# Relative position term by rotating the queries on chip, in place of a skewed trip through DRAM

## The diff under test

The place code is made of sine and cosine pairs, so a code at place (255 - i) + j is the code at j rotated by an angle that depends on i only. The query of each head is spread over the 128 code channels with `w_pos`, once straight and once with the channels of each pair exchanged (`u_ps`, contraction over 32 rows), multiplied with the cosines and signed sines of its own place on VectorE (`turned`), and the two halves are added on GpSimd (`aq`). Products of `aq` with fixed codes give the relative term in place, without a skew. For the core's own 128 keys both cases (j <= i and j >= i + 2) are computed and combined by a mask multiply and a predicated copy; for the other 128 keys only one case applies and the products are accumulated in PSUM onto the query-key product, with zero codes for the case that does not apply. Keys are rolled by core on the host so that the own tokens come first, which removes the selection multiplies. The query-key product now contracts over 32 rows (no zero padding). The positions multiply, the copies of `pos` and `qp`, the DRAM tensor and its 16 DMAs are gone; transposes of the first four heads are copied in pairs.

```diff
@@ gpsimd
-            nc.gpsimd.memset(qs[:], 0.0).then_inc(qs_zeroed, 1)
+            nc.gpsimd.memset(s1[:, :, OWN:], 0.0).then_inc(s1_zeroed, 1)
...
+            nc.gpsimd.tensor_tensor(res[:], x1[:, 0], bias1[:], ALU.add).then_inc(res_ready, 1)
+            for hd in range(HEADS):
+                pool.wait_ge(turned_ready, hd + 1)
+                nc.gpsimd.tensor_tensor(aq[:, hd], turned[:, hd, 0], turned[:, hd, 1], ALU.add).then_inc(aq_ready, 1)
@@ sync
-            for step, hd in ((span_out, 0), (span_out, 1), (span_out, 2), (span_out, 3), (span_out, 4), (skew, 0),
...
@@ vector
+            for hd in range(HEADS):
+                dve.wait_ge(u_full, hd + 1)
+                nc.vector.tensor_tensor(turned[:, hd].rearrange("p k t -> p (k t)"), u_ps[hd],
+                                        b_sb[:, B_TURN:B_TURN + 2 * NEXT], ALU.mult).then_inc(turned_ready, 1)
...
+            def l1_relative(pair):
+                dve.wait_ge(rel_full, pair + 1)
+                nc.vector.tensor_tensor(s1[:, 2 * pair:2 * pair + 2, 0:OWN], rel_ps[pair][:, 0], low, ALU.mult).then_inc(low_ready, 1)
+                dve.wait_ge(low_ready, pair + 1)
+                nc.vector.copy_predicated(s1[:, 2 * pair:2 * pair + 2, 1:NEXT], high, rel_ps[pair][:, 1]).then_inc(rel_ready, 1)
             def l1_scores(hd):
-                dve.wait_ge(skew_in[hd], 16)
-                dve.wait_ge(qk1_full, QK_BEFORE[hd])
+                dve.wait_ge(rel_ready, hd // 2 + 1)
+                dve.wait_ge(off_full, hd + 1)
...
+            for pair in range(PAIRS):
+                l1_relative(pair)
+                l1_scores(2 * pair)
+                l1_scores(2 * pair + 1)
+            for n in range(2, len(TURNS)):
+                l1_turn(n)
@@ tensor
-            positions(0, 0)
-            positions(0, 1).then_inc(pos_full, 1)
-            positions(1, 0)
-            positions(1, 1).then_inc(pos_full, 1)
...
+            def spread_queries(heads):
                 for kind in range(2):
+                    for hd in heads:
+                        g, rows = hd // IN_SET, head_rows(hd)
+                        w = B_POS + (kind * SETS + g) * P
+                        last = mm(u_ps[hd][:, kind * NEXT:(kind + 1) * NEXT], b_sb[rows, w:w + P], qs[rows, g])
+                        if kind:
+                            last.then_inc(u_full, 1)
+            pe.wait_ge(qs_dve, 1)
+            spread_queries((0, 1, 2, 3))
+            pe.wait_ge(qs_act, 1)
+            spread_queries((4, 5, 6))
+            pe.wait_ge(turned_ready, 1)
+            spread_queries((7,))
+            pe.wait_ge(k1_ready[0], 1)
+            keys(1)
+
+            def relative(pair):
+                pe.wait_ge(aq_ready, 2 * pair + 2)
+                if pair >= 2:
+                    pe.wait_ge(rel_ready, pair - 1)
+                for n in range(2):
+                    hd = 2 * pair + n
+                    mm(rel_ps[pair][:, 0, n], aq[:, hd, 0:OWN], b_sb[:, B_SAME:B_SAME + OWN])
+                    last = mm(rel_ps[pair][:, 1, n], aq[:, hd, 1:NEXT], b_sb[:, B_WRAP:B_WRAP + OWN])
+                last.then_inc(rel_full, 1)
+
+            def l1_qk(g):
+                pe.wait_ge(k1_ready[g], 1)
+                if g:
+                    pe.wait_ge(s1_ready, IN_SET)
+                for hd in range(g * IN_SET, (g + 1) * IN_SET):
+                    rows = head_rows(hd)
+                    mm(qk_ps[hd], qs[rows, g, 0:OWN], k1[rows, g], True, False)
+
+            def others(pair):
+                for hd in (2 * pair, 2 * pair + 1):
+                    mm(qk_ps[hd][:, OWN:], aq[:, hd, 0:OWN], b_sb[:, B_OFF_SAME:B_OFF_SAME + OWN], False, False)
+                    mm(qk_ps[hd][:, OWN:], aq[:, hd, 1:NEXT], b_sb[:, B_OFF_WRAP:B_OFF_WRAP + OWN], False, True
+                       ).then_inc(off_full, 1)
...
+            relative(0)
+            pe.wait_ge(turned_ready, HEADS - 1)
+            l1_qk(0)
+            others(0)
+            relative(1)
+            others(1)
+            pe.wait_ge(turned_ready, HEADS)
             for m in range(TT):
                 last = mm(v1_ps[:, m * C:(m + 1) * C], xnT[:, tile(m)], a_sb[:, A_V:A_V + C])
             last.then_inc(v1_full, 1)
...
+            relative(2)
             l1_turn(0)
+            relative(3)
+            l1_qk(1)
+            others(2)
             l1_turn(1)
+            pe.wait_ge(v1_ready, 1)
             l1_mix(0)
+            others(3)
+            l1_mix(1)
             l1_turn(2)
-            l1_mix(1)
             l1_turn(3)
...
```

More of the change, by code:

```diff
@@ L33 @@
 IN_SET = HEADS // SETS
-SPAN = 3 * OWN
-COPIED_BY = (0, 1, 0, 0, 0, 0, 1, 1)
-QK_ORDER, QK_BEFORE = (0, 1, 2, 6, 3, 7, 4, 5), (1, 2, 4, 6, 7, 8, 4, 6)
+NEXT = OWN + 1
+PAIRS = HEADS // 2
+TURNS = ((0, 2), (2, 4), (4, 5), (5, 6), (6, 7), (7, 8))
 EXPERTS, FF = 8, 512
@@ L57 @@
 W_Q, W_K, W_V, W_P, W0_COLS = 0, 128, 256, 384, 512
-A_SEL, A_Q = 0, TT * (OWN + 1)
-A_K = A_Q + 2 * SETS * P
+A_Q = 0
+A_K = A_Q + SETS * P
 A_V = A_K + SETS * P
 A_COLS = A_V + C
-B_POS, B_PE = 0, 2 * SETS * P
-B_FFN = B_PE + 2 * SPAN
+B_POS, B_TURN = 0, 2 * SETS * P
+B_SAME = B_TURN + 2 * NEXT
+B_WRAP = B_SAME + OWN
+B_OFF_SAME = B_WRAP + OWN
+B_OFF_WRAP = B_OFF_SAME + OWN
+B_LOW = B_OFF_WRAP + OWN
+B_HIGH = B_LOW + OWN
+B_FFN = B_HIGH + OWN
 B_COLS = B_FFN + C
@@ L80, in conv_attn_moe_kernel @@
         bank = [ctx.enter_context(nc.psum_tensor(f"bank{n}", [P, 512], F32)) for n in range(8)]
[L83 to L87, removed]
         e_sb = sb("e_sb", [P, E_COLS])
@@ L126, in conv_attn_moe_kernel @@
         xn = sb("xn", [P, TT, C])
-        xq = sb("xq", [P, OWN + 1])
         xnT = sb("xnT", [P, T])
-        pos = sb("pos", [P, SETS, SPAN])
-        qs = sb("qs", [P, HEADS, OWN])
+        qs = sb("qs", [P, SETS, NEXT])
+        turned = sb("turned", [P, HEADS, 2, NEXT])
+        aq = sb("aq", [P, HEADS, NEXT])
         k1 = sb("k1", [P, SETS, T])
         v1 = sb("v1", [P, TT, HEADS, HEADS, DH])
-        qp = sb("qp", [P, HEADS, SPAN])
         s1 = sb("s1", [P, HEADS, T])
@@ L174, in conv_attn_moe_kernel @@
         veps_ready, rstd_ready, xn_ready = sem("veps_ready"), sem("rstd_ready"), sem("xn_ready")
[L175 to L179, removed]
+        xnT_full, xnT_act, xnT_dve = map(sem, ["xnT_full", "xnT_act", "xnT_dve"])
+        qs_full, qs_act, qs_dve, s1_zeroed = map(sem, ["qs_full", "qs_act", "qs_dve", "s1_zeroed"])
+        u_full, turned_ready, aq_ready = map(sem, ["u_full", "turned_ready", "aq_ready"])
+        rel_full, low_ready, rel_ready, off_full = map(sem, ["rel_full", "low_ready", "rel_ready", "off_full"])
         k1_full, k1_ready = sem("k1_full"), [sem(f"k1_ready{g}") for g in range(SETS)]
         v1_full, v1_ready, v1_zeroed = sem("v1_full"), sem("v1_ready"), sem("v1_zeroed")
-        qk1_full, s1_ready, p1_ready = map(sem, ["qk1_full", "s1_ready", "p1_ready"])
-        s1T_full, s1T_act, s1T_dve = sem("s1T_full"), sem("s1T_act"), sem("s1T_dve")
+        s1_ready, p1_ready = map(sem, ["s1_ready", "p1_ready"])
+        s1T_full, s1T_ready = sem("s1T_full"), [sem(f"s1T_ready{n}") for n in range(len(TURNS))]
         rsum1_ready, rsum1T_full, rsum1T_ready = sem("rsum1_ready"), sem("rsum1T_full"), sem("rsum1T_ready")
         mix1_full, o1T_ready = sem("mix1_full"), sem("o1T_ready")
-        res_full, res_ready = sem("res_full"), sem("res_ready")
+        res_ready = sem("res_ready")
         ffn_full, stats3_ready, t2_ready = sem("ffn_full"), sem("stats3_ready"), sem("t2_ready")
@@ L199, in conv_attn_moe_kernel @@
         mix0_ps = [bank[2][:, 0:C], bank[3][:, 0:C]]
[L200 to L210, removed]
+        xnT_ps = [bank[7][:, 0:P], bank[6][:, 0:P]]
+        qs_ps = [bank[0][:, 0:NEXT], bank[4][:, 0:NEXT]]
+        k1_ps = [bank[7][:, 0:T], bank[7][:, T:2 * T]]
+        u_ps = [bank[n][:, 0:2 * NEXT] for n in (0, 1, 2, 3, 4, 5, 6, 0)]
+        rel_ps = [bank[n][:].rearrange("p (k h t) -> p k h t", k=2, h=2) for n in (1, 2, 1, 2)]
+        v1_ps = bank[0][:, 0:TT * C]
+        qk_ps = [bank[3 + hd % IN_SET][:, 0:T] for hd in range(HEADS)]
+        s1T_ps = [bank[n][:, 0:(to - at) * T] for (at, to), n in zip(TURNS, (7, 7, 7, 1, 2, 3))]
+        o1T_ps, rsum1T_ps, ffn_ps = bank[0][:, 0:P], bank[7][:, 0:P], bank[6][:, 0:C]
         xmT_ps, logits_ps = bank[1][:, 0:P], bank[2][:, 0:EXPERTS]
-        h_banks, y_banks = [3, 6, 7], [0, 5]
+        h_banks, y_banks = [3, 6, 7], [4, 5]
         def head_rows(hd):
@@ L226, in _ @@
             sp.dma_start(w1_sb[:], w1).then_inc(w1_in, 16)
+            sp.dma_start(m_sb[:], small).then_inc(m_in, 16)
             sp.dma_start(w2_sb[:], w2).then_inc(w2_in, 16)
[L228 to L238, removed]
-            for step, hd in ((span_out, 0), (span_out, 1), (span_out, 2), (span_out, 3), (span_out, 4), (skew, 0),
-                             (span_out, 5), (skew, 1), (skew, 2), (span_out, 6), (skew, 3), (span_out, 7), (skew, 4),
-                             (skew, 5), (skew, 6), (skew, 7)):
-                step(hd)
```

(237 more changed lines are left out.)

3 lines of the change are left out of this document (removed).

## The program it belongs to

```python
qk = jnp.einsum('bhqd,bhkd->bhqk', q, k)          # 8 heads of 16 channels, T = 256
p  = (sinusoidal_pe(T, D) @ w_pos).reshape(T, H, DH)
qp = jnp.einsum('bhqd,khd->bhqk', q, p)
scores = (qk + _skew(qp)) / jnp.sqrt(128.)        # _skew: pad one column, reshape, drop a row
attn = jax.nn.softmax(scores, axis=-1)
out = jnp.einsum('bhqk,bhkd->bhqd', attn, v) ... @ w_ffn + b_ffn
```

## Where the time went without the edit

| what | value |
|---|---|
| median time of 3 runs | 64.68 us (63.19 to 64.96) |
| span of the profiled execution, slowest core | 62.0 us |
| spans of the eight cores | 59.2 to 62.0 us |
| busy: PE, DVE, ACT, POOL | 49.2, 27.3, 26.9, 5.1 us |
| DMA issues of the skew | 8 writes of 192 KB, 5.0 us to landing; 8 reads of 128 KB, 4.4 us |

### Profiler output for the unedited kernel

How to read it: one execution, slowest core, us unless ns; L and a number is a source line. 1 busy time by engine, 2 the same in 40 slices (tenths; PEclk the granted TensorE clock), 3 DMA queues, 4 the chain that set the end, 5 groups by cost and what they waited for, 6 DMA issues and landing times.

```text
span 62.0 us, 925 instructions; the slowest of 8 cores (59.2 to 62.0 us)
## 1 busy us (share of the span) xinstructions
PE 49.2 (79%) x307; PEld 40.1 (65%) x307; DVE 27.3 (44%) x99; ACT 26.9 (43%) x83; POOL 5.1 (8%) x10
## 2 busy tenths in 40 slices
PE   2972989899999999922199990589599999999940
PEld 0311968766985668801199980575199999999930
DVE  1055268595474336020647802514417723344560
ACT  5321456303686451012486400756029876555500
POOL 6922100006000000000000000001100000000000
PEclk9999999999999999999985599999999999999999
DMA  0979999999899889677973485000000000000001
GB/s 0 167 40 336 290 244 321 323 328 338 285 349 391 306 339 354 174 190 200 321 165 86 44 193 170 5 0 0 0 0 16 0 0 0 0 0 0 0 0 42
DMA packets 3748, 9.33 MB, mean 150 GB/s; under 512 B 544, under 2 KB 2976, under 8 KB 3488
## 3 DMA queue, kind: packets, MB, share of 16 engines
q1 hardware_dynamic: 3744, 9.28, 52.4%
HBM read 7.64 MB, written 1.64 MB: 150 GB/s over the span
## 4 chain that ended last, share of the span: by engine, by line
issue 47%; PE 33%; DMA 7%; DVE 5%; POOL 2%; SPq 1%; POOLq 1%; DVEq 0%
PE bank L552 32%; DMA w_sb<-in_w_l 7%; POOL rstd L268 2%; DVE x L433 1%; POOLq L73 1%; DVE stats L438 1%; SPq L222 1%; SPq L221 1%; DVE k L406 1%; DVE xm L511 1%; DVE acc L546 1%; PE bank L758 1%; DVE xmT L513 0%; DVE p0T L423 0%; PE bank L625 0%
## 5 line engine op out<-in xcount | busy, mean ns | idle before, releaser
L354 ACT ACTIVATE h<-bank,m_sb 128x128 f32<-128x128 f32 x32 | 9.0, 379 | 6.2 <-PE bank L552 6.2
L552 PE MATMUL bank<-xmT,w_sb 128*128 128x128 f32 x64 | 8.4, 277 | 0.5 <-DVE xmT L513 0.5
L328 ACT ACTIVATE s<-s,ntop 128x256 f32<-128x256 f32 x8 | 4.0, 506 | 10.9 <-DVE ntop L483 10.8
L720 PE MATMUL bank<-e_sb,s 128*128 128x128 f32 x16 | 3.8, 339 | 6.1 <-ACT s L328 6.1
L552 PE MATMUL bank<-w_sb,h 128*128 128x128 f32 x64 | 8.1, 275 | 0.0
L552 PEld LDWEIGHTS bank<-xmT,w_sb 128*128 128x128 f32 x64 | 7.7, 192 | 0.6 <-issue 0.6
L552 PEld LDWEIGHTS bank<-w_sb,h 128*128 128x128 f32 x64 | 7.6, 192 | 0.0
L483 DVE CUSTOM_DVE_ANT_0 s<-bank,s 128x256 f32<-128x256 f32 x8 | 3.3, 424 | 8.8 <-DMA s<-span_dram 8.8
L720 PEld LDWEIGHTS bank<-e_sb,s 128*128 128x128 f32 x16 | 2.4, 174 | 6.9 <-ACT s L328 6.9
L552 PE MATMUL bank<-zeros 128*128 128x512 bf16 (+1 forms) x15 | 5.1, 472 | 1.2 <-DVE zeros L376 1.2
L552 PE MATMUL bank<-s1T,v 128*128 128x128 f32 x32 | 5.8, 321 | 0.0
(11 more groups left out here) (126 smaller groups left out, 64.9 us busy)
## 6 DMA issues: line engine op xcount, KB each, us to landing
w_sb<-in_w SPq DMA_DIRECT2D x2, 2048.0 KB, 17.9
span_dram<-qp SPq DMA_DIRECT2D x8, 192.0 KB, 5.0
s<-span_dram SPq DMA_DIRECT2D x8, 128.0 KB, 4.4
b_sb<-in_l_pos SPq DMA_DIRECT2D x1, 704.0 KB, 8.0
a_sb<-in_l_in SPq DMA_DIRECT2D x1, 577.0 KB, 9.0
b_sb<-in_b SPq DMA_DIRECT2D x1, 512.0 KB, 6.4
w_sb<-in_w_l SPq DMA_DIRECT2D x1, 256.0 KB, 4.6
e_sb<-in_early SPq DMA_DIRECT2D x1, 141.5 KB, 3.1
```

The lines of the kernel that those rows point to most:

```text
L328: nc.scalar.activation(s1[:, hd], s1[:, hd], ACT.Exp, bias=ntop1[:, hd:hd + 1], scale=-1.0, accum_out=sum1[:, hd:hd + 1]).then_inc(p1_read ...
L354: nc.scalar.activation(h[:, e, f], bank[h_banks[e % H_BANKS]][:, f * P:(f + 1) * P], ACT.Gelu_apprx_tanh, bias=m_sb[:, M_B1 + tile:M_B1 + ...
L552: return nc.tensor.matmul(dst, lhsT, rhs, start=start, stop=stop)
L720: last = nc.tensor.transpose(s1T_ps[hd][:, tile(b)], s1[:, hd, tile(b)], ident)
```

## Timing with the edit

New time over old: 1.023, so slower.

The changed kernel took 65.05 us (median of 4 runs, 64.53 to 65.30), the kernel before 64.82 us beside it (63.19 to 65.55); the ratio is 1.023, 95% interval 1.012 to 1.033. The same kernel timed once more later took 65.22 us against 63.04 us: ratio 1.032, interval 1.017 to 1.047. Both intervals lie above 1: the changed kernel is slower, by 2.3% and 3.2%. Comparisons leave disturbed executions out, so a ratio is not always that of the two medians.

A forecast was written before the change was run, and what follows sets the result against it. Stage 1 was held bound by the DRAM trip. Without it, 21 us plus 10.6, 2.5, 2 and 1.5 us was said to end near 38 to 38.5, not 41.47; 64.7 - 2.9 gives 61.8 us, range 59.8 to 64.2.

The forecast's parts named there:

- The DRAM trip sets the length of stage 1: Stage 1, core 1: VectorE waits 2.79 us for the DMA until 38.35 us; the result is scaled at 41.47 us.
- TensorE's queue is the new path, at 0.23 us for each full product: Stage 1 behind 21 us: 46 f32 multiplies of 128 columns on TensorE at 0.23 us each, 10.6 us.
- The query-key products: Stage 1 on TensorE: eight products, some 2.5 us, less than one after another since they use different rows.
- the 16 transposes: Stage 1 behind 21 us: 16 transposes were put at some 2 us.
- VectorE's multiplies end near 21 us, GpSimd's additions close behind: Stage 1, queries spread from about 17.2 us: eight VectorE multiplies at 0.42 us each, then the additions on GpSimd.
- the forecast's slower case: Around the norm: TensorE's clock falls to 1.2 GHz, additions take a microsecond each; near 66.5 us, slower by over 2% 0.09.
- The fall of the clock goes with the DMA waits, and no other comes: Stage 1: the stretch of fallen clock, granted 0.84 over 31 to 42 us, should go with the waits before it.
- The subtraction from the slowest core: Whole kernel: about 3 us saved against core 1's 41.47 us; 64.7 - 2.9 gives about 61.8 us on all cores.

## Afterwards

### Why the prediction was wrong

The forecast was 61.8 us, 2.9 us faster; the kernel took 65.05 us against 64.82 us and is 2 to 3% slower (ratios 1.023 and 1.032). The main cause of the measured outcome is TensorE's clock. The change took away the position multiplies that had run between stage 0 and the layer norm (four products, eight multiply records, 2.75 us). TensorE then idled 2.2 us, its granted clock fell to 0.50 on every core right behind the norm, for about 3 us on some cores and 10 us on others, and the stage (from the second layer-norm tile to the scaling of stage 1's result), now bound by TensorE, took 23.2 to 26.2 us. With nine multiplies of zeros (fills) put into that idle stretch the clock stayed at 1.00 and the stage took 21.9 us on all eight cores; the kernel's ratio to the one before went from 1.023 and 1.032 to 0.991.

- **The DRAM trip sets the length of stage 1: right.** With the 16 transfers left out and the skewed term set to zero by one GpSimd memset, the old kernel went from 63.02 to 59.19 us and its stage from a mean of 24.1 us to 19.6 us on all cores.
- **TensorE's queue is the new path, at 0.23 us for each full product: right, but only with the clock held.** Then leaving out eight products shortened the stage by 1.78 us, 0.22 us each. The forecast put stage 1's result at 38 to 38.5 us for a norm tile at 15.02 us, a stage of 23 to 23.5 us. Its terms do not give that: 21 + 10.6 + 2.5 + 2 + 1.5 is 37.6 us, a stage of 22.6 us and a gain of 3.9 us in place of 2.9. With the clock held the stage measured 21.9 us. The query-key products took 1.4 us where the sum has 2.5, the 16 transposes 2.6 us where it has 2.
- **VectorE's multiplies end near 21 us, GpSimd's additions close behind: right with the clock held.** The forecast has the multiplies end 6.0 us behind the norm tile; with nine fills they ended 6.1 us and the additions 6.8 us behind it (core 1), in the changed kernel, at half clock, the multiplies ended 7.2 to 7.7 us behind it. The eight multiplies took 2.76 us together and GpSimd's eight additions 3.00 us, 0.38 us each; the microsecond each that the forecast's slower case took for an addition is wrong.
- **The fall of the clock goes with the DMA waits, and no other comes: the step that failed.** The old fall did go, with the clock at 1.00 from about 28 us to the end of stage 1. A new one came at the norm, and the sum has no term for it. The forecast named it as the way to a slower kernel, but gave that side a chance of 0.09, though the diff shows that the work ahead of the norm goes. Its 66.5 us for that case lies near the 65.05 us measured in part by luck, as it counts in the additions that took 0.38 us and not one. The price of the fall is 1.2 to 4.2 us a core, mean 25.0 - 21.9 = 3.1 us. The Trainium skill, page "TensorE: Matmul & The Clock Gate", section "HAM oscillation — how this bites in real kernels", says that waits between bursts throttle TensorE, so that the next burst starts at half rate; this case's traces agree in kind, with a shorter wait than the 3 to 5 us of its example (idle 2.17 us, then a granted clock of 0.50).
- **The subtraction from the slowest core: mis-sized.** The forecast took the new stage off the old kernel's worst core, with a stage of 26.5 us, where the mean was 24.1 us. So even with the clock held, the kernel is 0.9% faster (interval 2.6% faster to 0.8% slower), not 4.5%. Over those of the compared executions that have the spans of every core, the spans averaged over all eight cores are 59.8 us before, 61.9 us changed and 58.2 us with nine fills, but those of the slowest core 60.8, 63.1 and 60.2 us: with the clock held the change gains 1.6 us on the mean and 0.7 us on the slowest core. In the old profile the core with the earliest norm had the longest stage (tile at 15.02 us, 26.5 us) and the one with the latest nearly the shortest (16.70 us, 22.4 us). In the profile with fills the stage is the same 21.9 us for all while the norm tile starts between 14.71 and 17.93 us, and the latest is the slowest core, at 60.4 us. The same shows in the two profiles before and after: the slowest core had a stage of 26.5 us from 15.02 us on before (span 62.0 us), and one of 26.2 us from 16.79 us on after (63.5 us). That the DMA waits took up late starts by rule is a reading of these profiles; no run was made on it.

The mean stages, from one profile of each kernel, can be put in a row: 24.1 us before; without the trip 5.9 us less (18.15 us, an estimate, as the memset's 1.44 us is subtracted); the new work net of the old adds 3.8 us (to 21.94); the clock adds 3.1 us (to 25.0). The trip paid for the work, and the clock took more than the rest. The mean stage is 0.9 us longer than before, the time 1.5 to 2 us; by the reading above, the rest is the differences between cores that the waits no longer take up.

What stays open: why the clock came back after about 3 us on some cores and 10 us on others. Both kinds occur in one execution of one program, and which core is which changes between executions. The long kind behind the norm was seen in the changed kernel alone: on five and on four of the eight cores in its two profiles, and on one core with four fills; the old kernel without its position multiplies idled the same 2.17 us and had only short falls behind the norm. So the work behind the norm seems to matter too, which no run tested.

### What to carry to other kernels

When a change removes work from TensorE ahead of a wait, ask whether that work also held its clock, even where the work itself lay off the path; price the stretch behind the wait at 0.50 as well, above all if the change makes TensorE the path there. A busy row near nine does not show it, but the granted clock of a window beside the count of instructions in it does. And a gain measured against the slowest core of one profile counts its bad luck in: take the stage on all cores, and ask whether a wait that goes was taking up differences that came from earlier.

### What was not expected of the hardware

- Partly filled idle time gives a mixed result. With four multiplies of zeros in place of nine (1.31 us idle) the clock held through stage 1 on five of eight cores, fell briefly on two and long on one. In the old kernel without the trip TensorE idled 1.24 us at the same place, and the clock held on all eight.
- A GpSimd memset of 128x2048 f32 (1.80 us) beside VectorE's `tensor_scalar` of 128x128 f32, SBUF to SBUF, stretched the latter from 0.35 to 1.79 us; beside GpSimd's 128x128 addition it took 0.47 us. Both times VectorE's instruction ended 0.08 us behind GpSimd's (16.08 and 16.00 us, 15.18 and 15.10 us on core 1). The Trainium skill, page "GPSIMD Engine Reference", section "1. Specifications", has the two engines share their SBUF interfaces, with contention in some forms of VectorE's instructions; the rows agree, in that VectorE's instruction was held up.
- Four products that contract over 32 rows each and stream 256 columns took 0.71 us together at full clock (eight records); the padded 128-row ones of the kernel before took 0.46 us each (2.75 us for six):

```profile
20.66 0.71 PE L534 MATMUL bank<-k,qs 32*128 32x256 f32 x8
```
